# Attention with error-compensated weights: one VectorE instruction for the low parts of both heads of a batch

## The chip, the cores and the metric

One Trainium2 chip, 8 cores, one program on each core with its own data. The metric is the device time in microseconds of the slowest core.

## The reference, cut to what matters

```python
# layer 0; x is [4, 4096, 1024], 16 heads of 64
x = x + attn(layernorm(x))        # L0_attn_ref
x = x + ffn(layernorm(x))         # bit-linear FFN, inner size 4096
def attn(x):
    h = einsum('bse,end->bsnd', x, proj_weight)
    q = einsum('bsnd,ndh->bsnh', h, attn_weight)
    w = softmax(einsum('bsnh,brnh->bsnr', q, h) / 64, axis=-1)
    v = einsum('brnd,ndh->brnh', h, value_weight)
    return einsum('bsnr,brnh->bsnh', w, v).reshape(b, s, -1) @ out_w.T + out_b
```

## The kernel before

Each core takes 2048 query rows of one sequence: it projects all 4096 rows, runs attention over 8 pairs of heads, and then the FFN. Attention is cut into 384 batches of 3, 3 and 2 key blocks in turn (128 triples); a batch holds both heads (hx) of a pair, with 512 queries to each key block. For every batch `t`, TensorE makes the scores of each head, ScalarE takes the exponential of each head from PSUM into `w` (f32), and VectorE makes `wlo`, what is left of it after its upper 16 bits are taken; TensorE then multiplies the values by the upper and by the low parts (`av`) and sums both (`psm`). TensorE issues `scores(t+1, 1)` ahead of `batch(t)`, that is behind all of `batch(t-1)`; in `batch(t)` the scores of head 0 of batch `t+2` stand between the products with the upper parts and the wait for the low parts. Small jobs (queries, values and weights of a later pair) use the free PSUM bank of a batch of two blocks (`t % 3 == 2`); ScalarE has in the same batches, behind both exponentials, its part of the job and one pass of 128x2048 over the FFN's weights. All engines work in program order, with semaphores between them.

Of the kernel before, what the change touches and what calls it, by code (L numbers as in the profile page):

```python
# [115 lines left out]
def build_program():  # L116
# [486 lines left out]
    def _(te):  # L603
# [171 lines left out]
        def batch(t):  # L775
            n, its = t // 12, range(BATCH[t][0], sum(BATCH[t]))
            whi = [[w16[:, t % 3, hx, 1024 * i + 1:1024 * (i + 1):2] for hx in range(2)]
                   for i in range(len(its))]
            wl = [[wlo[:, t % 3, hx, 512 * i:512 * (i + 1)] for hx in range(2)]
                  for i in range(len(its))]  # L780
            if t == 0:
                te.wait_ge(v_hl, 64)
            if t % 12 == 0 and n:
                te.wait_ge(v_ae, n)
            if t % 48 == 0 and t:
                te.wait_ge(v_ms, JOB_NO["v", t // 48, 7] + 1)
            te.wait_ge(a_e, 2 * t + 2)
            for i, it in enumerate(its):
                value(it, whi[i], 0, first=True)
            scores(t + 2, 0)  # L790
            te.wait_ge(v_wl, 2 * t + 2)
            for i, it in enumerate(its):
                mm = value(it, wl[i], 1, last=True)
            if t % 12 == 11:
                mm.then_inc(t_al, 1)
            if t % 12 == 0 and n:
                te.wait_ge(v_sm, n)
            for i, it in enumerate(its):
                for g, w in enumerate((whi[i][0], wl[i][0], whi[i][1], wl[i][1])):
                    mm = te.matmul(psm[32 * g:32 * g + 32, :], onesb[:], w,  # L800
                                   start=(it % 32 == 0), stop=(it % 32 == 31),
                                   tile_position=(0, 32 * g))
            mm.then_inc(t_av, 1)
# [113 lines left out]
    def _(ac):  # L917
# [127 lines left out]
        for t in range(NBT):  # L1045
            n, bt = t // 12, t % 12
            for hx in range(2):
                if t or hx:
                    exponential(t, hx)
            if t in JOB_AT and JOB_AT[t][0] == "q":  # L1050
                job_q(*JOB_AT[t][1:])
            elif t in JOB_AT and JOB_AT[t][0] == "w":
                job_w(*JOB_AT[t][1:])
            if n and bt == 8:
                rows_hi(n - 1)
            if t in SIDE_AT:
                j, i, w = SIDE_AT[t]
                c, buf = CHUNKS[j], raw[0][:, i * 2048:(i + 1) * 2048]
                if w != "sign":
                    ac.wait_ge(d_rp[i], 16 * (j + 1))  # L1060
                if w == "size":
                    u = 32 + 2 * j + i
                    ac.activation(buf, buf, AFT.Abs, accum_out=asum[:, u:u + 1]).then_inc(a_wd, 1)
                elif w == "round":
                    if c == 16 and i == 0:
                        ac.wait_ge(v_ms, JOB_NO["wd",] + 1)
                    ac.activation(buf, buf, AFT.Identity, bias=m23[:, 0:1],
                                  scale=sw[:, c // 8:c // 8 + 1]).then_inc(a_id, 1)
                elif w == "sign":
                    ac.wait_ge(a_id, 2 * c + i + 1)  # L1070
                    if i == 0 and c:
                        ac.wait_ge(o_wq, 16 * c)
                    ac.activation(qb[:, i * 2048:(i + 1) * 2048], buf, AFT.Sign,  # L1073
                                  bias=m23[:, 1:2], scale=1.0,
                                  saturate=False).then_inc(a_tq, 1)
                else:
                    o = 4 * (c - NCH) + 2 * i
                    ac.activation(ow_hi[:, o:o + 2, :], buf.rearrange("q (t n) -> q t n", t=2),
                                  AFT.Copy).then_inc(a_ow, 1)
# [43 lines left out]
    def _(v):  # L1123
# [106 lines left out]
        def job(kind, p=0, k=0, t=None):  # L1230
            j = (kind, p, k)[:{"ws": 1, "wd": 1, "q": 3, "w": 3, "v": 3}.get(kind, 2)]
            v.wait_ge(t_ms, JOB_NO[j] + 1)
            out = job_out(j)
            if kind == "w":
                v.wait_ge(a_wf, 2 * p + k + 1)
                v.scalar_tensor_tensor(ow_l[:, p, k * 512:(k + 1) * 512], out, kv[:, 1:2],
                                       ow_u[:, p, k * 512:(k + 1) * 512],
                                       ALU.mult, ALU.subtract)
            elif kind == "q":
                v.wait_ge(a_q, 4 * p + k + 1)  # L1240
                two = q_stage(p, k)
                v.scalar_tensor_tensor(two[:, 1, :], out, 1.0 / 64, two[:, 0, :], ALU.mult, ALU.subtract)
                v.reduce_max(mq[:, k:k + 1], two[:, 0, :], axis=AX.X, apply_absolute_value=True)
            elif kind == "v":
                v.tensor_copy(vv[p % 2][:, k // 4, 8 * (k % 4):8 * (k % 4) + 8, :],
                              ps16[:, 3072:4096].rearrange("q (c n) -> q c n", n=128))
            elif kind == "vb":
                block_out(p, out)
            elif kind == "mt":
                maxima(4, out)  # L1250
            elif kind == "mb":
                cbv = cb[:, p % 2, :].rearrange("q (s t) -> q s t", t=2)
                ov = out[:, 0:8].rearrange("q (s t) -> q s t", t=2)
                for hx in range(2):
                    v.tensor_scalar(cbv[:, :, hx], ov[:, :, hx],
                                    mhB[:, 2 * p + hx:2 * p + hx + 1], None, ALU.mult)
            elif kind == "ws":
                v.tensor_scalar(wbar[:, 0:2], out[:, 0:2], 1.0 / (E * INNER), 1e-5,
                                ALU.mult, ALU.max)
                v.drain()  # L1260
                v.reciprocal(sw[:, 0:2], wbar[:, 0:2])
            elif kind == "wd":
                v.tensor_scalar(wbar[:, 2:3], out[:, 0:1], 1.0 / (E * INNER), 1e-5,
                                ALU.mult, ALU.max)
                v.drain()
                v.reciprocal(sw[:, 2:3], wbar[:, 2:3])
            elif kind == "mht":
                maxima(8, out)
            else:

                v.tensor_scalar(mhB[:], out[:, 0:16], nbs[:, 0:1], None, ALU.mult)
            v.drain().then_inc(v_ms, 1)  # L1272
# [68 lines left out]

        w16 = w32.bitcast(BF16)

        def low(t, hx):
            m = BATCH[t][1]
            v.wait_ge(a_e, 2 * t + hx + 1)
            if t >= 3:
                v.wait_ge(t_av, t - 2)
            if t == 1 and hx == 0:

                for k in range(4):
                    v.wait_ge(d_hs[k], 16 * stored_before(64 + k))
            v.scalar_tensor_tensor(wlo[:, t % 3, hx, 0:512 * m],  # L1353
                                   w32[:, t % 3, hx, 0:512 * m], HA,
                                   w16[:, t % 3, hx, 1:1024 * m:2],
                                   ALU.mult, ALU.subtract).then_inc(v_wl, 1)

        def sums_out(n):
            v.wait_ge(t_av, 12 * n + 12)
# [12 lines left out]
        def values_out(n):  # L1372
            v.wait_ge(t_al, n + 1)
            v.tensor_copy(at32[:], av[:]).then_inc(v_ae, 1)
# [16 lines left out]

        for t in range(NBT):
            n, bt = t // 12, t % 12
            early = t in JOB_AT and JOB_AT[t][0] != "q"
            if early:
                job(*JOB_AT[t])
            low(t, 0)
            if t in JOB_AT and not early:
                job(*JOB_AT[t])
            if n and bt == 0:  # L1400
                values_out(n - 1)
            low(t, 1)
            if n and bt == 0:
                sums_out(n - 1)
            if t == 0:
                max_h()
            if t == 51:
                v.wait_ge(a_wd, 16)
                v.reduce_sum(asum3[:, 2:3], asum[:, 32:48], axis=AX.X)
                v.drain().then_inc(v_wd, 1)  # L1410
            if n and bt == 3:
                recips(n - 1)
            if n and bt == 6:
                normed(n - 1)
            if n and bt == 9:
                rows_lo(n - 1)
            for h in range(2):
                if t - h in SIDE_AT and SIDE_AT[t - h][2] == "split":
                    ow_low(CHUNKS[SIDE_AT[t - h][0]] - NCH, 2 * SIDE_AT[t - h][1] + h)
# [143 lines left out]
```

## Time and profile before

| what | value |
|---|---|
| time, median of 3 runs (lowest to highest) | 2608.09 us (2605.34 to 2785.86) |
| profiled execution, its own time / its span | 2604.93 us / 2603.3 us |
| spans of the eight cores | 2582.7 to 2603.3 us |
| busy over the span: PE / DVE / ACT | 2398.4 (92%) / 2004.1 (77%) / 1690.1 (65%) us |
| attention, 440 to 1780 us (1340 us): busy PE / DVE / ACT | 1209.49 / 1275.60 / 1205.65 us |
| `wlo` instructions (L1353) | 768, 1177.9 us busy |
| exponentials (L979) | 768, 1025.0 us busy |
| chain of waits, by engine | PE 56%, issue 14%, ACT 11%, DVE 11%, DVEq 6% |

Times are those of the slowest core, core 2. DVE is VectorE, ACT is ScalarE, PE is TensorE; DVEq is VectorE's sequencer, "issue" time in which an engine waited for nothing that the profile shows. The granted TensorE clock is 1.00 in nearly all of the attention stretch.

### The profile page before, as it was taken

How to read it: one execution, taken by the hardware profiler on the slowest of the kernel's cores; microseconds unless marked ns; L12 is line 12 of the kernel's file. 1: busy time of each engine (PE TensorE's matmuls, PEld its weight loads, DVE VectorE, ACT ScalarE, POOL GpSimd, SP SyncE). 2: the span in 40 equal slices, each digit the busy share in tenths (PEclk: the TensorE clock that was granted, in tenths of full speed). 3: DMA queues.
4: the chain of work that ended last, by engine and by line, in shares of the span. 5: the costliest groups of instructions: out<-in, count | busy, mean ns of one | idle time of the engine just before them, and what ended most of it. 6: DMA issues, size and time to landing. Idle time of an engine off the chain costs nothing.

```text
span 2603.3 us, 73778 instructions; the slowest of 8 cores (2582.7 to 2603.3 us)
## 1 busy us (share of the span) xinstructions
PE 2398.4 (92%) x29958; PEld 1147.9 (44%) x29974; DVE 2004.1 (77%) x2299; ACT 1690.1 (65%) x1526; POOL 263.9 (10%) x385
## 2 busy tenths in 40 slices
PE   4999978999989989999879899898999999999998
PEld 2444433444444434444434344443444444444444
DVE  6777759999999999999999899997555545545553
ACT  5656649989989989989978899984232222223221
POOL 1234321001010010010100100002000000000000
PEclk9889989999999999999999999999999999999999
DMA  7778623332322332322323322216100010010000
GB/s 229 238 249 259 216 76 123 112 101 90 103 64 88 104 93 71 115 63 75 121 82 103 95 71 68 82 42 218 50 34 25 25 49 25 25 41 33 17 9 25
DMA packets 91516, 241.46 MB, mean 93 GB/s; under 512 B 40624, under 2 KB 40752, under 8 KB 80944
## 3 DMA queue, kind: packets, MB, share of 16 engines
q1 hardware_dynamic: 72256, 182.71, 22.7%
q0 software_dynamic: 18928, 54.02, 5.9%
q8 instruction: 245, 4.01, 0.6%
q14 instruction: 87, 0.71, 0.1%
HBM read 181.76 MB, written 42.07 MB: 86 GB/s over the span
## 4 chain that ended last, share of the span: by engine, by line
PE 56%; issue 14%; ACT 11%; DVE 11%; DVEq 6%; DMA 1%; ACTq 0%; POOLq 0%; POOL 0%; SPq 0%
PE pf_g L880 8%; PE pf_d L861 8%; PE pf_u L888 8%; ACT w L979 8%; DVE wlo L1353 7%; PE ph L730 7%; PE ps L700 6%; PE av L770 6%; PE pf_d L827 4%; PE psm L800 4%; DVEq L1272 3%; PE pf_t L847 1%; DVEq L1389 1%; ACT qb L1073 1%; DVEq L1368 1%
## 5 line engine op out<-in xcount | busy, mean ns | idle before, releaser
L1353 DVE SCALAR_TENSOR_TENSOR wlo<-w 128x1536 bf16<-128x1536 f32 (+1 forms) x768 | 1177.9, 1580 | 58.9 <-issue 33.5
L979 ACT ACTIVATE w<-ps,cb 128x1536 f32<-128x1536 f32 (+1 forms) x768 | 1025.0, 1402 | 142.1 <-PE ps L700 141.1
L700 PE MATMUL ps<-qq,hb 128*32 128x512 f16 x8192 | 593.6, 379 | 58.3 <-ACT w L979 27.2
L700 PEld LDWEIGHTS ps<-qq,hb 128*32 128x32 f16 x8192 | 237.2, 95 | 311.0 <-issue 180.6
L770 PE MATMUL av<-wlo,vv 128*32 128x512 bf16 x4096 | 293.9, 381 | 66.9 <-DVE wlo L1353 59.2
L770 PE MATMUL av<-w,vv 128*32 128x512 bf16 x4096 | 309.0, 390 | 13.6 <-ACT w L979 6.8
L800 PE MATMUL psm<-w,onesb 128*32 128x512 bf16 x2048 | 308.5, 395 | 2.1 <-issue 2.1
L800 PE MATMUL psm<-wlo,onesb 128*32 128x512 bf16 x2048 | 288.7, 380 | 0.0
L1108 ACT ACTIVATE f_sg<-pf_g,f_sc 128x512 f32<-128x512 f32 x128 | 87.9, 687 | 256.9 <-PE pf_g L880 256.7
L880 PE MATMUL pf_g<-f_wg,f_xT 128*128 128x512 fp8e4 x1024 | 241.9, 379 | 1.4 <-ACT f_xT L1089 1.4
L888 PE MATMUL pf_u<-f_wu,f_xT 128*128 128x512 fp8e4 x1024 | 241.9, 379 | 0.0
L1493 DVE TENSOR_TENSOR f_gu<-f_sg,pf_u 128x512 f32<-128x512 f32 x128 | 87.8, 686 | 187.4 <-PE pf_u L888 176.6
L1094 ACT COPY f_gT<-pf_t 128x1024 bf16<-128x1024 bf16 x60 | 57.6, 1015 | 268.2 <-PE pf_t L847 268.2
L861 PE MATMUL pf_d<-f_wd,f_gT 128*128 128x512 fp8e4 x960 | 210.0, 379 | 0.0
L770 PEld LDWEIGHTS av<-wlo,vv 128*32 128x32 f16 x4096 | 100.4, 95 | 233.0 <-issue 186.8
L770 PEld LDWEIGHTS av<-w,vv 128*32 128x32 f16 x4096 | 114.3, 95 | 113.5 <-issue 41.7
L800 PEld LDWEIGHTS psm<-w,onesb 128*32 128x32 bf16 x2048 | 117.7, 96 | 82.0 <-issue 9.0
L888 PEld LDWEIGHTS pf_u<-f_wu,f_xT 128*128 128x128 bf16 x1024 | 100.3, 98 | 120.7
L880 PEld LDWEIGHTS pf_g<-f_wg,f_xT 128*128 128x128 bf16 x1024 | 99.6, 98 | 118.4 <-issue 1.5
L730 PE MATMUL ph<-lnT_hi,pw_hi 128*32 128x512 f16 x2048 | 141.5, 422 | 2.1 <-ACT pw_hi L929 2.1
L861 PEld LDWEIGHTS pf_d<-f_wd,f_gT 128*128 128x128 bf16 x960 | 93.1, 98 | 109.7
L730 PE MATMUL ph<-lnT_lo,pw_lo 128*32 128x512 f16 x2048 | 136.7, 414 | 0.0
(192 smaller groups left out, 2333.1 us busy)
## 6 DMA issues: line engine op xcount, KB each, us to landing
raw<-wgT SPq DMA_DIRECT2D x32, 1024.0 KB, 7.3
raw<-wuT SPq DMA_DIRECT2D x32, 1024.0 KB, 6.9
raw<-wdT SPq DMA_DIRECT2D x32, 1024.0 KB, 5.7
xa<-x_full SPq DMA_DIRECT2D x32, 512.0 KB, 9.8
h_d<-hst POOLq DMA_DIRECT2D x96, 128.0 KB, 6.0
hb<-h_d SPq DMA_DIRECT2D x6, 2048.0 KB, 11.0
raw<-owT SPq DMA_DIRECT2D x8, 1024.0 KB, 9.4
rbc<-rc_d SPq DMA_DIRECT2D x64, 128.0 KB, 3.3
```

The costliest lines, as they stand in the source:

```text
L700: mm = te.matmul(score(hx, m)[32 * g:32 * g + 32, i * 512:(i + 1) * 512], hb[:, p % 2, hx, rc * 128 + 32 * g:rc * 128 + 32 * g + 32], qq[p ...
L730: mm = te.matmul(ph[s % 4][32 * g:32 * g + 32, :], w[:, c, o:o + 32], l[:, b % 2, c, :], start=(j == 0 and c == 0), stop=(j == 1 and c == ...
L770: mm = te.matmul(av[32 * g:32 * g + 32, :], v[:, g // 2, rc, o:o + 32], w[g // 2], start=(first and rc == 0), stop=(last and rc == 31), ti ...
L800: mm = te.matmul(psm[32 * g:32 * g + 32, :], onesb[:], w, start=(it % 32 == 0), stop=(it % 32 == 31), tile_position=(0, 32 * g))
L827: mm = te.matmul(pf_d[eh][:], atl[:, i % 2, p, j, :], o[:, p, eh * 512:(eh + 1) * 512], start=(j == 0 and p == 0), stop=(j == 1 and p == 7))
L861: mm = te.matmul(pf_d[eh][:], g_rows(j)[:, ic * 128:(ic + 1) * 128], f_wd[:, ic, eh * 512:(eh + 1) * 512], start=(ic == 0), stop=(ic == 31))
L880: mm = te.matmul(pf_g[n % 2][:], f_xT[:, i % 2, c * 128:(c + 1) * 128], f_wg[:, ib, c], start=(c == 0), stop=(c == 7))
L888: mm = te.matmul(pf_u[n % 2][:], f_xT[:, i % 2, c * 128:(c + 1) * 128], f_wu[:, ib, c], start=(c == 0), stop=(c == 7))
L979: ac.activation(w32[:, t % 3, hx, 0:512 * m], score(hx, m), AFT.Exp, bias=cb[:, p % 2, 2 * sc + hx:2 * sc + hx + 1], scale=esc_r).then_inc ...
L1108: ac.activation(f_sg[:, n % 2, :], pf_g[n % 2][:], AFT.Silu, scale=f_sc[:, i % 2, 0:1]).then_inc(f_si, 1)
L1353: v.scalar_tensor_tensor(wlo[:, t % 3, hx, 0:512 * m], w32[:, t % 3, hx, 0:512 * m], HA, w16[:, t % 3, hx, 1:1024 * m:2], ALU.mult, ALU.su ...
L1493: v.tensor_tensor(gu, f_sg[:, n % 2, :], pf_u[n % 2][:], ALU.mult).then_inc(f_gud, 1)
```

## The change

`low(t)` takes both heads in one instruction of up to 128x3072, waits for the exponentials of both, and signals once per batch; in the first batch of a block of queries (`t % 12 == 0`, from t = 12) the two instructions are kept, since another copy goes between them. A job of VectorE now always stands ahead of `low`; the jobs "q" stood between the two heads before. Three kinds of job with one last result ("w", "q", "v") signal from that instruction in place of a `drain`. ScalarE's rounding pass takes its constant as an immediate (`Copy`) in place of a bias tile (`Identity`).

```diff
@@ batch (TensorE)
-            te.wait_ge(v_wl, 2 * t + 2)
+            te.wait_ge(v_wl, t + 1)
@@ round (ScalarE)
-                    ac.activation(buf, buf, AFT.Identity, bias=m23[:, 0:1],
+                    ac.activation(buf, buf, AFT.Copy, bias=M23,
                                   scale=sw[:, c // 8:c // 8 + 1]).then_inc(a_id, 1)
@@ job (VectorE): "w", and in the same way the last instruction of "q" and of "v"
-                                       ALU.mult, ALU.subtract)
+                                       ALU.mult, ALU.subtract).then_inc(v_ms, 1)
+                return
@@ low (VectorE)
-        def low(t, hx):
+        def low(t, a=0, b=2):
             m = BATCH[t][1]
-            v.wait_ge(a_e, 2 * t + hx + 1)
+            v.wait_ge(a_e, 2 * t + b)
             if t >= 3:
                 v.wait_ge(t_av, t - 2)
-            if t == 1 and hx == 0:
+            if t == 1:
                 for k in range(4):
                     v.wait_ge(d_hs[k], 16 * stored_before(64 + k))
-            v.scalar_tensor_tensor(wlo[:, t % 3, hx, 0:512 * m],
-                                   w32[:, t % 3, hx, 0:512 * m], HA,
-                                   w16[:, t % 3, hx, 1:1024 * m:2],
-                                   ALU.mult, ALU.subtract).then_inc(v_wl, 1)
+            made = v.scalar_tensor_tensor(wlo[:, t % 3, a:b, 0:512 * m],
+                                          w32[:, t % 3, a:b, 0:512 * m], HA,
+                                          w16[:, t % 3, a:b, 1:1024 * m:2],
+                                          ALU.mult, ALU.subtract)
+            if b == 2:
+                made.then_inc(v_wl, 1)
@@ order of VectorE's work in a batch
-            early = t in JOB_AT and JOB_AT[t][0] != "q"
-            if early:
-                job(*JOB_AT[t])
-            low(t, 0)
-            if t in JOB_AT and not early:
+            if t in JOB_AT:
                 job(*JOB_AT[t])
             if n and bt == 0:
+                low(t, 0, 1)
                 values_out(n - 1)
-            low(t, 1)
-            if n and bt == 0:
+                low(t, 1, 2)
                 sums_out(n - 1)
+            else:
+                low(t)
```

## Rows read from the trace of the kernel before

**Rows 1.** Timeline of ScalarE: start us, length us, what, count, idle before
```profile
1114.16 1.12 ACT L979 ACTIVATE w<-ps,cb 128x1024 f32<-128x1024 f32 x1 [1.10 <-PE ps L700]
1115.17 0.59 ACT L957 ACTIVATE qst<-ps 128x512 f16<-128x512 f32 x1
1115.65 2.00 ACT L1073 ACTIVATE qb<-raw,m 128x2048 fp8e4<-128x2048 f32 x1
1117.54 1.54 ACT L979 ACTIVATE w<-ps,cb 128x1536 f32<-128x1536 f32 x1
1119.33 5.41 ACT L979 ACTIVATE w<-ps,cb 128x1536 f32<-128x1536 f32 x4 [0.24 <-PE ps L700]
```

**Rows 2.** Timeline of VectorE, same stretch and columns
```profile
1110.13 1.75 DVE L1353 SCALAR_TENSOR_TENSOR wlo<-w 128x1536 bf16<-128x1536 f32 x1
...
1117.47 0.68 DVE L1243 TENSOR_REDUCE mq<-qst 128x1 f32<-128x512 f16 x1
1118.40 4.56 DVE L1353 SCALAR_TENSOR_TENSOR wlo<-w 128x1024 bf16<-128x1024 f32 x3 [0.26 <-issue]
```

More of the change, by code:

```diff
@@ L1242, in job @@
                 v.scalar_tensor_tensor(two[:, 1, :], out, 1.0 / 64, two[:, 0, :], ALU.mult, ALU.subtract)
-                v.reduce_max(mq[:, k:k + 1], two[:, 0, :], axis=AX.X, apply_absolute_value=True)
+                v.reduce_max(mq[:, k:k + 1], two[:, 0, :], axis=AX.X,
+                             apply_absolute_value=True).then_inc(v_ms, 1)
+                return
             elif kind == "v":
                 v.tensor_copy(vv[p % 2][:, k // 4, 8 * (k % 4):8 * (k % 4) + 8, :],
-                              ps16[:, 3072:4096].rearrange("q (c n) -> q c n", n=128))
+                              ps16[:, 3072:4096].rearrange("q (c n) -> q c n", n=128)
+                              ).then_inc(v_ms, 1)
+                return
             elif kind == "vb":
```

## The prediction

> In attention VectorE is busy 95% of the time, but what sets the pace is as much a ring of all three engines, and the change lengthens it. The ring: the low parts of a triple's first batch (call it A) end at 1111.88; only then can TensorE finish batch A and make head 1's scores of batch A+2, so that exponential starts at 1114.16, 2.28 us later [rows 1, 2]. Behind it ScalarE does the job (0.59), the weight pass (2.00) and then the two exponentials of batch A+3, ending at 1119.08 and 1120.87 [rows 1]. Before, VectorE began on head 0 at the first of them and was done at 1122.96: 11.08 us from triple to triple [rows 2]. Now the one instruction waits for the second. A triple without a ScalarE job then needs about 2.28 + 1.12 + 1.90 + 1.44 + 1.50 = 8.25 us to the start and 3.35 us for the instruction, 11.6 us, against 10.2 us for the same sum with head 0 taken 1.44 us earlier.
>
> So each of the 97 triples whose first batch is merged loses some 1.35 us, about 1.0 us where a "q" job already stretched the old one: near 124 us. The other 31 keep two instructions.
>
> What the change saves lies on VectorE: the idle 0.26 us ahead of the first instruction behind a job, with the lost overlap about 0.33 us for each of 100 jobs [rows 2], and about 0.07 us of fixed cost for each of 353 merges (two back to back take some 3.42 us). These 58 us fall mostly into VectorE's new wait. The rounding pass may give back some 5 us. Projection and FFN stay. Sum: 2608 + 124 - 10 = 2722 us.
>
> The strongest way to the other side: TensorE and ScalarE run further ahead than the rows show, the ring doesn't bind, and VectorE's 58 us come off in full, 2550 us.
>
> I predict 2722 us, range 2685 to 2755; faster by over 2% 0.07, within 2% 0.11, slower by over 2% 0.82.

## The result, and the profile after

The kernel after takes 2706.24 us (median of 4 runs, 2704.06 to 2714.23) against 2609.4 us for the kernel before on the same chip: ratio 1.0383, 95% interval 1.0358 to 1.0408. It is slower by 97 us between the medians, 100 us by the ratio. Some executions of a kernel run 3 to 9% longer, with a granted clock of 0.82 to 0.95 on some cores, and no ratio here uses them.

| | before | after |
|---|---|---|
| profiled execution, span of the slowest core | 2603.3 us | 2703.7 us |
| busy PE / DVE / ACT over the span | 2398.4 / 2004.1 / 1690.1 us | 2396.4 / 1979.8 / 1683.8 us |
| granted TensorE clock of that core | 0.984 | 0.983 |
| attention, 500 to 1700 us: busy DVE | 1140.72 us of 1200 | 1050.40 us of 1200 |
| there, VectorE idle ahead of `wlo`, ended by ScalarE's exponential | 19.4 us | 133.1 us |
| there, that idle, ended by nothing the profile shows ("issue") | 28.2 us | 3.8 us |

None of the three engines has more work than before; VectorE has 24 us less. From the first exponential of attention to the last it was 1419 us (357.5 to 1776.8) and is 1517 us (358.6 to 1875.9), 98 us more; the stretches ahead of it and behind it grew by 1 us each. So the loss lies in attention, where all three wait more. Three of the costliest groups of the kernel before (line, engine, operation, tiles and shapes, count; busy us, mean ns of one; idle us before them and what ended most of it):

```profile
L1353 DVE SCALAR_TENSOR_TENSOR wlo<-w 128x1536 bf16<-128x1536 f32 (+1 forms) x768 | 1177.9, 1580 | 58.9 <-issue 33.5
L979 ACT ACTIVATE w<-ps,cb 128x1536 f32<-128x1536 f32 (+1 forms) x768 | 1025.0, 1402 | 142.1 <-PE ps L700 141.1
...
L770 PE MATMUL av<-wlo,vv 128*32 128x512 bf16 x4096 | 293.9, 381 | 66.9 <-DVE wlo L1353 59.2
```

and the same three of the kernel after:

```profile
L1359 DVE SCALAR_TENSOR_TENSOR wlo<-w 128x3072 bf16<-128x3072 f32 (+2 forms) x415 | 1156.1, 2790 | 181.4 <-ACT w L979 166.9
L979 ACT ACTIVATE w<-ps,cb 128x1536 f32<-128x1536 f32 (+1 forms) x768 | 1022.9, 1405 | 247.7 <-PE ps L700 246.7
...
L770 PE MATMUL av<-wlo,vv 128*32 128x512 bf16 x4096 | 293.3, 381 | 180.2 <-DVE wlo L1359 175.6
```

A ring, that is a circle of waits, can be read off the rows after: VectorE waits for ScalarE, ScalarE for TensorE's scores, TensorE for VectorE. Each idle time is longer than before: 181.4 us for 58.9, 247.7 for 142.1, 180.2 for 66.9. The timeline of ScalarE in the kernel after, one turn of that circle (start us, length us, line, operation, tiles, count, idle before), answers to [rows 1]:

```profile
1133.37 1.12 ACT L979 ACTIVATE w<-ps,cb 128x1024 f32<-128x1024 f32 x1 [1.93 <-PE ps L700]
1134.38 2.00 ACT L1067 ACTIVATE raw<-raw,sw 128x2048 f32<-128x2048 f32 x1
1136.27 6.83 ACT L979 ACTIVATE w<-ps,cb 128x1536 f32<-128x1536 f32 x5
1145.03 1.12 ACT L979 ACTIVATE w<-ps,cb 128x1024 f32<-128x1024 f32 x1 [1.93 <-PE ps L700]
```

and VectorE of the kernel after in the same stretch answers to [rows 2]:

```profile
1127.74 3.36 DVE L1359 SCALAR_TENSOR_TENSOR wlo<-w 128x3072 bf16<-128x3072 f32 x1 [2.25 <-ACT w L979]
...
1139.40 3.36 DVE L1359 SCALAR_TENSOR_TENSOR wlo<-w 128x3072 bf16<-128x3072 f32 x1 [2.14 <-ACT w L979]
```

The low parts of a triple's first batch end at 1131.10; head 1's exponential of the third batch starts 2.27 us later, at 1133.37, as it did 2.28 us later before. Then the pass, then two exponentials of 1.54 us (start to start about 1.44), the second of which ends near 1139.25; VectorE has sat idle for 2.14 us and starts at 1139.40. From 1127.74 to 1139.40 it is 11.66 us. The chain of waits of the kernel after, over the piece before that, walks the same ring piece by piece (start us, length us, what):

```profile
1105.15 3.37 DVE wlo L1359
1108.52 0.14 issue
1108.65 0.83 PE av L770 x12
1109.48 0.69 PE psm L800 x10
1110.17 0.47 PE ps L700 x6
...
1110.78 0.04 ACT w L979
...
1111.79 0.86 ACT raw L1067
...
1113.69 1.54 ACT w L979
...
1115.39 1.31 DVE wlo L1359
```

The last piece begins a triple whose first batch keeps two instructions: there VectorE starts after one exponential of 1.54 us behind the pass, not two.

The pace of triples, from the start of one exponential of head 1 of a third batch to the next, read from timelines in stretches with "v" jobs alone. The pattern repeats every four triples: the first value is the triple that keeps two instructions also in the kernel after, the next two are plain ones, that is without further work of ScalarE, and the last holds ScalarE's pass over `at`:

| kernel | four triples, us | sum |
|---|---|---|
| before | 11.09, 10.48, 10.61, 10.91 | 43.09 |
| after | 10.90, 11.67, 11.67, 12.18 | 46.42 |

Each of the three merged triples lost 1.06 to 1.27 us; the unmerged one gained 0.19 us.

### The profile page after: what moved, and what is told of

Its sections match the earlier page's. It is cut to its first block, busy times and chain, and to the rows that moved or that the text cites. A ratio compares the mean times of both kernels' runs of the same rounds, so it can differ in the third digit from the quotient of the medians.

```text
span 2703.7 us, 72634 instructions; the slowest of 8 cores (2681.0 to 2703.7 us)
## 1 busy us (share of the span) xinstructions
PE 2396.4 (89%) x29974; PEld 1149.5 (43%) x29974; DVE 1979.8 (73%) x1946; ACT 1683.8 (62%) x1526; POOL 264.0 (10%) x385
## 4 chain that ended last, share of the span: by engine, by line
PE 48%; DVE 20%; ACT 15%; issue 14%; DVEq 2%; DMA 0%; ACTq 0%; POOLq 0%; POOL 0%; SPq 0%
DVE wlo L1359 17%; ACT w L979 10%; PE pf_g L880 8%; PE pf_d L861 8%; PE pf_u L888 8%; PE ph L730 6%; PE av L770 4%; PE pf_d L827 4%; PE psm L800 4%; PE ps L700 3%; ACT qb L1073 1%; PE pf_t L847 1%; ACT raw L1067 1%; PE pth L611 1%; DVEq L1376 0%
## 5 line engine op out<-in xcount | busy, mean ns | idle before, releaser
L1359 DVE SCALAR_TENSOR_TENSOR wlo<-w 128x3072 bf16<-128x3072 f32 (+2 forms) x415 | 1156.1, 2790 | 181.4 <-ACT w L979 166.9
L979 ACT ACTIVATE w<-ps,cb 128x1536 f32<-128x1536 f32 (+1 forms) x768 | 1022.9, 1405 | 247.7 <-PE ps L700 246.7
L770 PE MATMUL av<-wlo,vv 128*32 128x512 bf16 x4096 | 293.3, 381 | 180.2 <-DVE wlo L1359 175.6
L770 PE MATMUL av<-w,vv 128*32 128x512 bf16 x4096 | 308.7, 390 | 10.2 <-DVE at L1382 6.9
```

Of the source, the lines that this page charges most:

```text
L770: mm = te.matmul(av[32 * g:32 * g + 32, :], v[:, g // 2, rc, o:o + 32], w[g // 2], start=(first and rc == 0), stop=(last and rc == 31), ti ...
L979: ac.activation(w32[:, t % 3, hx, 0:512 * m], score(hx, m), AFT.Exp, bias=cb[:, p % 2, 2 * sc + hx:2 * sc + hx + 1], scale=esc_r).then_inc ...
L1359: made = v.scalar_tensor_tensor(wlo[:, t % 3, a:b, 0:512 * m], w32[:, t % 3, a:b, 0:512 * m], HA, w16[:, t % 3, a:b, 1:1024 * m:2], ALU.mu ...
```

## The experiments

Beside the first four experiments the kernel before took 2618.24 to 2620.98 us, beside the last two 2604.89 to 2613.79 us, so ratios to it are what to compare, not times. The expectations in microseconds were counted from about 2608 us. The first four results lie outside them as times (by 1 to 6 us), and inside once their ratios are applied to 2608 us (2714, 2590, 2590 and 2702 us). Each diff is against the kernel after.

### Two instructions, each behind both heads' exponentials

```diff
-            v.wait_ge(a_e, 2 * t + b)
+            v.wait_ge(a_e, 2 * t + (b if t % 12 == 0 and t else 2))
...
             else:
-                low(t)
+                low(t, 0, 1)
+                low(t, 1, 2)
```

> The kernel after, with two instructions for the low parts in every batch again, but each of them waits for the exponentials of both heads, as the merged one does. Ring theory (what costs is that head 0 waits for head 1's exponential in the first batch of a triple): the start stays where it is and the pair takes 3.42 us in place of 3.35, so about the time of the kernel after plus 0.07 us for each of 97 merged triples, 2706 + 7, between 2700 and 2720 us; triples of 11.7 us. Rival (the long instruction itself costs, by holding a buffer or a port longer): the time goes back to before or below, 2570 to 2615 us.

Measured: 2725.99 us, ratio 1.0406 (1.0381 to 1.0431). The pace is 10.90, 11.74, 11.74, 12.25 us: that of the kernel after, plus 0.07 us in each triple that was merged there. VectorE of this kernel, timeline:

```profile
1101.61 3.42 DVE L1359 SCALAR_TENSOR_TENSOR wlo<-w 128x1536 bf16<-128x1536 f32 x2 [1.50 <-ACT w L979]
...
1113.35 3.43 DVE L1359 SCALAR_TENSOR_TENSOR wlo<-w 128x1536 bf16<-128x1536 f32 x2 [1.40 <-ACT w L979]
```

The instructions are short again (two in 3.42 us) and the loss is all there. What costs is the wait, not the long instruction.

### Two instructions, each behind its own head

```diff
             else:
-                low(t)
+                low(t, 0, 1)
+                low(t, 1, 2)
```

> The kernel after, with two instructions in every batch, each waiting for its own head's exponential, as in the kernel before; jobs ahead of them, dropped drains and the immediate constant stay. Ring theory: the loss is gone, triples fall from 11.67 to about 10.3 us, and about 0.2 to 0.33 us for each of some 96 drains is kept where VectorE has no slack: 2575 to 2600 us. Rival (the job order or the drains made the kernel slower, not the merging): 2680 us or more.

Measured: 2601.06 us, a single execution, so it has no interval; against 2618.24 to 2620.98 us for the kernel before it is 0.7% less. Its pace is 10.91, 10.31, 10.32, 10.83 us, sum 42.37. ScalarE and then VectorE of this kernel, timeline:

```profile
1011.74 1.12 ACT L979 ACTIVATE w<-ps,cb 128x1024 f32<-128x1024 f32 x1 [0.57 <-PE ps L700]
1012.75 0.62 ACT L968 ACTIVATE ahl<-at 128x512 f16<-128x512 f32 x1
1013.27 2.00 ACT L1073 ACTIVATE qb<-raw,m 128x2048 fp8e4<-128x2048 f32 x1
1015.17 6.83 ACT L979 ACTIVATE w<-ps,cb 128x1536 f32<-128x1536 f32 x5
```

```profile
1016.88 3.42 DVE L1359 SCALAR_TENSOR_TENSOR wlo<-w 128x1536 bf16<-128x1536 f32 x2 [0.41 <-ACT w L979]
1020.22 0.68 DVE L1386 SCALAR_TENSOR_TENSOR ahl<-ahl,at 128x512 f16<-128x512 f16 x1
1020.82 3.42 DVE L1359 SCALAR_TENSOR_TENSOR wlo<-w 128x1536 bf16<-128x1536 f32 x2
1024.16 0.68 DVE L1248 COPY vv<-ps 128x1024 f16<-128x1024 f16 x1
1024.76 4.18 DVE L1359 SCALAR_TENSOR_TENSOR wlo<-w 128x1024 bf16<-128x1024 f32 x3
```

VectorE starts at 1016.88, 0.17 us after the first of the two exponentials ends (1015.17 + 1.54), while the second still runs. So the other parts of the change (job order, dropped drains, immediate constant) cost nothing by themselves; the rival that blamed them falls. That they gain 0.7% rests on this one execution and on the pace, 42.37 us against 43.09.

### Two instructions in the first batch of a triple alone

```diff
+            elif t % 3 == 0:
+                low(t, 0, 1)
+                low(t, 1, 2)
             else:
                 low(t)
```

> The kernel after, with two instructions in the first batch of each triple alone (behind ScalarE's weight pass); the other two batches of a triple stay merged. Ring theory: the wait for ScalarE sits in the first batch, so nearly all of the loss is gone, 2570 to 2600 us, and the merges left save or cost under 10 us against two instructions everywhere. Rival (each merge costs its share, 353 merges alike): 256 of the 353 merges remain, so about 2609 + 97 * 256 / 353, near 2675 us.

Measured: 2604.37 us, ratio 0.993 (0.9906 to 0.9954). With 256 of the 353 merges still in, the loss is gone, and they gain nothing measurable either: the pace is 10.96, 10.31, 10.36, 10.83 us, sum 42.46. VectorE of this kernel waits a little before both kinds:

```profile
1018.44 3.43 DVE L1359 SCALAR_TENSOR_TENSOR wlo<-w 128x1536 bf16<-128x1536 f32 x2 [0.33 <-ACT w L979]
...
1022.73 3.36 DVE L1359 SCALAR_TENSOR_TENSOR wlo<-w 128x3072 bf16<-128x3072 f32 x1 [0.26 <-ACT w L979]
```

### Merged in the first batch of a triple alone

```diff
+            elif t % 3:
+                low(t, 0, 1)
+                low(t, 1, 2)
             else:
                 low(t)
```

> The kernel after, merged in the first batch of each triple alone, two instructions in the other two. Ring theory: all of the loss is there, 2695 to 2715 us. Rival (each merge costs its share): 97 of 353 merges remain, about 2630 us.

Measured: 2718.76 us, ratio 1.0359 (1.0322 to 1.0396), the pace of the kernel after to 0.02 us (10.90, 11.67, 11.66, 12.18). 97 merges carry the whole loss, to within the intervals.

### The merging with the drains and the old rounding pass put back

```diff
-                                       ALU.mult, ALU.subtract).then_inc(v_ms, 1)
-                return
+                                       ALU.mult, ALU.subtract)      # "w"; "q" and "v" alike
...
-                    ac.activation(buf, buf, AFT.Copy, bias=M23,
+                    ac.activation(buf, buf, AFT.Identity, bias=m23[:, 0:1],
```

> The merging alone: the kernel after with the drains behind the jobs and the Identity rounding pass put back; the jobs stay ahead of the one instruction. Ring theory: the drains' time lies on VectorE, which now waits anyway, so only the rounding pass (0.09 us in each of some 36 triples of the ring) shows: 0.0 to 0.3% over the kernel after, ratio to before 1.037 to 1.043. Rival (parts add up; the kernel with both its own waits and without drains took 0.7% less than before): ratio about 1.045.

Measured: 2713.01 us, ratio 1.0388 (1.0367 to 1.0409), beside 1.0383 (1.0358 to 1.0408) with them gone. VectorE of this kernel:

```profile
1101.02 0.68 DVE L1245 COPY vv<-ps 128x1024 f16<-128x1024 f16 x1
1101.96 2.29 DVE L1355 SCALAR_TENSOR_TENSOR wlo<-w 128x2048 bf16<-128x2048 f32 x1 [0.26 <-issue]
1105.87 3.36 DVE L1355 SCALAR_TENSOR_TENSOR wlo<-w 128x3072 bf16<-128x3072 f32 x1 [1.62 <-ACT w L979]
```

The 0.26 us behind the job are back and the wait for ScalarE is shorter, 1.62 us against 1.98 us in the same place of the kernel after. What the dropped drains save on VectorE only lengthens its wait. The pace differs by about 0.09 us in some of the triples, which is the longer rounding pass, and stays within the intervals.

### ScalarE's weight passes over half of their columns

```diff
-                    ac.activation(buf, buf, AFT.Copy, bias=M23,
+                    ac.activation(buf[:, 0:1024], buf[:, 0:1024], AFT.Copy, bias=M23,
...
+                    z = 2048 if c == 0 else 1024
-                    ac.activation(qb[:, i * 2048:(i + 1) * 2048], buf, AFT.Sign,
+                    ac.activation(qb[:, i * 2048:i * 2048 + z], buf[:, 0:z], AFT.Sign,
```

> The kernel after, with ScalarE's rounding and sign passes over 1024 of their 2048 columns (the other half of the FFN's weights is left unconverted; the first chunk's sign pass is whole). Ring theory: the pass stands between the last exponential of a triple and the two that VectorE's merged instruction waits for, so each shorter pass (some 0.9 us) takes that much from the triple, from 11.67 to about 10.75 us, in some 75 triples: near 70 us, ratio to before 1.008 to 1.02. Rival (VectorE's or TensorE's own work sets the pace of the kernel after, ScalarE's pass is hidden): no change, 1.035 to 1.04.

This kernel leaves half of the FFN's weights unconverted. Measured: 2668.9 us, ratio 1.0243 (1.0205 to 1.0281). The direction is the ring's, the size about half: some 37 us less than the kernel after where 70 were expected; a plain merged triple went from 11.67 us down to 11.42 or 11.53 us, not to 10.75. ScalarE of this kernel shows why:

```profile
1118.58 1.13 ACT L1067 ACTIVATE raw<-raw,sw 128x1024 f32<-128x1024 f32 x1
1119.61 1.54 ACT L979 ACTIVATE w<-ps,cb 128x1536 f32<-128x1536 f32 x1
1121.74 5.41 ACT L979 ACTIVATE w<-ps,cb 128x1536 f32<-128x1536 f32 x4 [0.59 <-PE ps L700]
```

Between the two exponentials ScalarE now idles, for head 1's scores. The chain of waits of this kernel (start us, length us, what):

```profile
1104.34 3.36 DVE wlo L1360
1107.70 0.14 issue
...
1110.22 1.55 ACT w L979
...
1115.90 3.37 DVE wlo L1360
1119.27 0.14 issue
1119.41 0.83 PE av L770 x12
1120.24 0.69 PE psm L800 x10
1120.92 0.67 PE ps L700 x10
...
1121.74 1.56 ACT w L979
...
1123.46 3.37 DVE wlo L1360
1126.83 0.14 issue
```

A second ring lay close behind the first: from the low parts of the triple's second batch (end 1119.27) through TensorE to the same last exponential, without the pass, then through the low parts of the next first batch to those of the next second. It too goes through the merged instruction, and one turn of it, from 1107.70 to 1119.27, took 11.57 us. So shortening the pass alone cannot give the loss back.

## Why the kernel became slower, and where the prediction was right and where not

The change merged VectorE's two low-part instructions of a batch into one that waits for both heads' exponentials, and dropped drains behind VectorE's jobs. It was forecast slower, 2722 us within 2685 to 2755; measured were 2706.24 us, 3.8% over the kernel before.

**The main cause** is the wait for the second head's exponential, in the first batch of the 97 triples (of 128) where that batch is merged. On ScalarE that batch's exponentials stand behind the exponentials of the third batch before it and a weight pass of 2.00 us. Two short instructions let VectorE start on head 0 behind the first exponential; the merged one waits another exponential, 1.44 us. A ring runs from these low parts through TensorE, which makes head 1's scores of the third batch only behind all products of the first, and through ScalarE to the low parts of the next triple's first batch. One turn of it grew by nearly as much, from 10.31 to 11.67 us. Four experiments show it. With the two instructions put back but each made to wait for both heads, the kernel still took 1.0406 times the kernel before; with each waiting for its own head, 2601.06 us against 2618 to 2621 (one execution); with two instructions in the first batch of a triple alone, 0.993; with the merging there alone, 1.0359. So the length of the instruction costs nothing measurable, and neither do the merges in the other two batches.

**The ring, forecast at 11.6 us for a merged triple without a ScalarE job, measured 11.67.** Its path held, and most of its terms: 2.27 us from the end of the low parts to head 1's exponential of the third batch (2.28 forecast), 1.89 us for the pass (1.90), 1.43 us from one exponential to the next (1.44), 3.36 us for the instruction (3.35). Two were off and nearly cancelled, which is luck: that exponential counts 1.01 us to the start of the pass, not its whole 1.12, and from the start of the last exponential to VectorE's start it is 1.70 us, not 1.50.

**The step that was mis-sized is the pace it was compared with.** The prediction took the ring of the old order, 10.2 us, for the old pace of a plain triple (one without a further job of ScalarE), and so booked 1.35 us of loss for each. That ring is real: with two instructions that wait for their own heads, and no drains, such triples take 10.31 us, and 11.67 - 10.31 is 1.36. But the kernel before did not run at it: its two plain triples took 10.48 and 10.61 us and lost 1.19 and 1.06 us. There VectorE itself was the limit. VectorE, then ScalarE of the kernel before, one turn without a larger gap:

```profile
1029.68 5.70 DVE L1353 SCALAR_TENSOR_TENSOR wlo<-w 128x1024 bf16<-128x1024 f32 x4 [0.26 <-issue]
1035.30 0.16 DVE L1367 TENSOR_TENSOR rcp<-t 128x8 f32<-128x8 f32 x1
1035.54 0.20 DVE L1369 RECIPROCAL rcp<-rcp 128x8 f32<-128x8 f32 x1
1036.00 3.43 DVE L1353 SCALAR_TENSOR_TENSOR wlo<-w 128x1536 bf16<-128x1536 f32 x2 [0.26 <-ACT w L979]
1039.35 0.68 DVE L1245 COPY vv<-ps 128x1024 f16<-128x1024 f16 x1
1040.29 5.70 DVE L1353 SCALAR_TENSOR_TENSOR wlo<-w 128x1024 bf16<-128x1024 f32 x4 [0.26 <-issue]
```

```profile
1030.07 6.83 ACT L979 ACTIVATE w<-ps,cb 128x1536 f32<-128x1536 f32 x5
```

From job to job it is 10.61 us, with no gap on VectorE beyond 0.26 us, one of them behind a job's drain. The gap at 1036.00 is put down to ScalarE, but the exponential needed there, the third of the five, had ended near 1034.5 (1030.07 + 2 x 1.42 + 1.54); it stands behind a drain as well. Head 0's low parts of the first batch start at 1031.96, the third of the four, and their exponential had ended at 1031.61. The next turn, 10.68 us, is of the same kind: they start at 1042.57, the exponential had ended at 1042.20.

Over four triples the merging cost 46.42 - 42.37 = 4.05 us against two instructions that wait for their own heads, but the kernel after lost only 46.42 - 43.09 = 3.33 us against the kernel before. Two sums say the same. With the drains and the old rounding pass kept, the merging (with the new job order) costs 3.9% (1.0388), about 101 us against the 124 forecast, and dropping them under it gives back nothing measurable, where 10 us were forecast. Or the other parts of the change come first and gain 0.7%, near 19 us (one execution), and the merging on top of them costs 4.5% (1.0383 less 0.993), near 118 us. Either way it is about 100 us net where 114 were forecast.

**That VectorE's savings would fall into its own wait** held. With drains and the old rounding pass put back under the merging the ratio was 1.0388 beside 1.0383: no difference. Without the merging, the dropped drains, the job order and the shorter rounding pass together gave 0.7%, in the one execution that shows it. Which of the three gave how much of it was not separated. The Trainium skill, "VectorE: DVE Perf Modes", section "The TRN2 errata", says that the latency between instructions is paid once by a large tile and once by each of many small ones. The traces agree in direction: 3.36 us for the merged instruction against 3.42 us for the pair. But in a pair the second starts about 0.08 us before the first has ended, so the merge gives 0.07 us, not the 0.15 us by which two instructions of 1757 ns exceed one of 3365 ns.

**The way to the other side** (ScalarE and TensorE run ahead, the ring doesn't bind, 2550 us) did not come: in the kernel after, VectorE stood 2.14 us for ScalarE in a plain triple, and even with two instructions that wait for their own heads it starts 0.17 us behind the first exponential and the pace is the ring's 10.31 us. The Trainium skill, "Perfetto Trace Analysis", section "Identifying the Most-Contended Engine", calls the engine with the highest occupancy the most contended one (TensorE it judges by other measures) and says to optimize it first. Here VectorE was busy 95% of attention; its work fell, and the time rose, because its start was moved to a later point of a ring whose turn was nearly as long as VectorE's own work.

**What a shorter pass would show** was expected too large ahead of an experiment; the prediction does not use it. With ScalarE's weight passes over half of their columns the kernel took 1.0243 times the kernel before, where 1.008 to 1.02 was expected: the pass is on the ring, but a second ring, past TensorE's scores of head 1 and without the pass, holds a merged triple at 11.42 to 11.53 us.

## What to carry to other kernels

Before two instructions are merged, look at when the input of each comes: the merged one starts at the later time, and where the pair sits in a loop through several engines the difference between the two arrivals is paid each turn, while the saving is only what two instructions back to back take longer than one (here 1.44 us of waiting against 0.07). Busy shares do not show this; add up one turn of each ring from a timeline, and compare it with the pace that the kernel has, not with the ring's own sum, since another engine may be holding it. In the other two batches of a triple, where VectorE waited some 0.5 us or less ahead of the merged instruction, merging cost and gained nothing measurable (0.993 with it, one execution at 0.993 without it), so it can be decided batch by batch.

## What the runs showed of the hardware

- A `drain` behind a job of VectorE costs more than the 0.26 us gap that the profile shows. With it, from the start of a 128x1024 copy to the next instruction it was 0.94 us (1039.35 to 1040.29 in the kernel before); without it 0.60 us, as the next instruction starts 0.08 us before the copy ends (1024.16 to 1024.76 in the kernel with two instructions that wait for their own heads). That is 0.34 us a job.
- ScalarE's pass over 128x2048 takes 1999 ns as `Copy` with an immediate constant and 2086 ns as `Identity` with a bias tile (48 of each): 87 ns less, both differences together.
- `scalar_tensor_tensor` over 128x3072 takes 3365 ns, over 128x1536 1757 ns, over 128x2048 2283 ns: going from 1536 to 3072 columns adds 1.05 ns a column, and so does going from 2048 to 3072 (1.06), so the two heads in one instruction cost no more per column than one.
